# Image rounds of a fused transformer: spreading a norm's inverse deviations without diagonals

**Trace summary.** One profiled execution on the slowest core, in us unless ns is written; L12 is line 12 of the kernel. 1 busy time (PEld: TensorE's weight loads), 2 busy tenths in 40 slices (PEclk: granted clock), 3 DMA queues, 4 the chain that ended last, 5 costly groups with the idle time before them and its releaser, 6 DMA issues. The chain is left out here.

```text
span 4629.1 us, 135640 instructions
## 1 busy us (share of the span) xinstructions
PE 4065.8 (88%) x50498; PEld 3267.1 (71%) x50498; DVE 2870.9 (62%) x5184; ACT 2267.2 (49%) x4908; POOL 1898.1 (41%) x3632
## 2 busy tenths in 40 slices
PE   5899999999999999999999998679999998996666
PEld 4677777777777777777777776468888887885555
DVE  3566666666666666666666666365666665763555
ACT  2455655556556565665656555333333333332333
POOL 3365565655656556565555655321221211210000
PEclk7899999999999999999999999755555555555676
DMA  6556656465565655656556563232222232211221
GB/s 96 65 72 86 74 81 90 71 87 72 83 87 72 86 72 85 84 72 89 71 85 80 75 86 54 75 75 62 62 63 66 53 70 68 53 31 55 72 72 53
DMA packets 724089, 336.24 MB, mean 73 GB/s; under 512 B 570332, under 2 KB 663604, under 8 KB 723404
## 3 DMA queue, kind: packets, MB, share of 16 engines
q1 hardware_dynamic: 723788, 331.75, 45.8%
HBM read 197.34 MB, written 134.25 MB: 72 GB/s over the span
## 5 line engine op out<-in xcount | busy, mean ns | idle before, releaser
L1146 DVE TENSOR_TENSOR hs<-gl,P 128x544 f32<-128x544 f32 x512 | 368.3, 719 | 457.9 <-PE P L657 401.9
L1115 DVE TENSOR_REDUCE nmx<-P 91x3 f32<-91x816 f32 x512 | 512.8, 1002 | 186.0 <-PE P L532 164.4
L575 PE MATMUL P<-hs,w_s 128*128 128x272 f32 x2048 | 574.2, 404 | 0.0
L568 PE MATMUL P<-x,w_s 128*128 128x272 f32 x2048 | 565.9, 402 | 0.0
L913 ACT ACTIVATE gl<-P,vec_s 128x272 f32<-128x272 f32 x1024 | 435.8, 484 | 251.4 <-PE P L568 248.6
L1558 POOL TENSOR_TENSOR gram<-gram,mask_s 128x512 f32<-128x512 f32 x136 | 184.9, 1359 | 824.3 <-ACT gram L1483 824.2
L932 ACT ACTIVATE pT<-P 91x816 f32<-91x816 f32 x512 | 433.7, 847 | 57.9 <-PE P L547 47.1
L682 POOL TENSOR_TENSOR nparts<-nmx,ones_s 91x3 bf16<-91x3 f32 x512 | 106.3, 208 | 835.8 <-DVE nmx L1115 773.5
L568 PEld LDWEIGHTS P<-x,w_s 128*128 128x128 f32 x2048 | 360.9, 191 | 110.6 <-issue 38.7
L575 PEld LDWEIGHTS P<-hs,w_s 128*128 128x128 f32 x2048 | 351.1, 191 | 42.9
L1617 DVE TENSOR_TENSOR inv<-inv,tmp 128x62 f32<-128x62 f32 (+15 forms) x527 | 350.4, 665 | 22.9 <-issue 4.1
(11 more groups left out here) (206 smaller groups left out, 8665.3 us busy)
## 6 DMA issues: line engine op xcount, KB each, us to landing
kin<-feat_d SPq DMA_DIRECT2D x68, 768.0 KB, 8.7
feat_d<-feat SPq DMA_DIRECT2D x128, 318.5 KB
xb<-in_x SPq DMA_DIRECT2D x64, 429.0 KB, 9.7
qk_d<-parts SPq DMA_DIRECT2D x512, 51.0 KB
feat_d<-feat SPq DMA_DIRECT2D x64, 315.0 KB
qs<-qk_d SPq DMA_DIRECT2D x64, 204.0 KB, 4.5
ks<-qk_d SPq DMA_DIRECT2D x64, 204.0 KB, 4.7
rd<-read_d SPq DMA_DIRECT2D x192, 45.5 KB
```

The lines of the kernel that those rows point to most:

```text
L568: last = mm(P[:, 2 * (e % 2) + k, 0:L], w1_s[:, e, k * D:(k + 1) * D], x2[:, p, :], start=True, stop=True)
L575: last = mm(P[:, 7, 0:L], w2_s[:, e, k, :], hs[:, e, k, :], start=False, stop=(e == E1 - 1 and k == 1))
L1115: V.tensor_reduce(nmx[:, h % 2, :], P[0:RT, 0:2, 0:3 * HALF].rearrange("p a (t c) -> p t a c", t=3), AX.XY, ALU.max, negate=True).then_inc ...
L1146: V.tensor_tensor(hs[:, e, :, :], gl[:, e % 2, :, :], P[:, 4 + e % 2, 0:L].unsqueeze(1).to_broadcast([128, 2, L]), ALU.mult)\
```

**Old kernel.**

| what | value |
| --- | --- |
| median of 3 runs | 4617.69 us (4615.75 to 4626.77) |
| the profiled execution's own time | 4630.92 us |
| its span in the trace | 4629.1 us |
| TensorE busy | 4065.8 us, 88% |
| TensorE weight loads busy | 3267.1 us, 71% |
| VectorE busy | 2870.9 us, 62% |
| ScalarE busy | 2267.2 us, 49% |
| GpSimd busy | 1898.1 us, 41% |

**Task.**

```python
def _layernorm(x, axis=-1, eps=1e-05):
    m = jnp.mean(x, axis=axis, keepdims=True)
    v = jnp.var(x, axis=axis, keepdims=True)
    return (x - m) / jnp.sqrt(v + eps)
...
    h = _L0_tok_ref(x, L0_tok_W, L0_tok_b, L0_tok_cls_token, L0_tok_pos_emb)
    h = jnp.concatenate([h, txt], axis=1)
    h = h + _L0_attn_ref(_layernorm(h, axis=-1), ...)   # softmax attention, then a norm of its own
    h = h + _L0_ffn_ref(_layernorm(h, axis=-1), ...)    # 8 experts, the best 2 weighed per token
    h = h + _L1_attn_ref(_layernorm(h, axis=-1), ...)   # a recurrence over images
    h = h + _L1_ffn_ref(_layernorm(h, axis=-1), ...)    # 16 experts, one per image
```

**Modification.**

`spread` takes the column of inverse deviations itself as weights, repeated 128 times by a zero stride, and streams the 91x91 identity instead of the diagonal. The diagonal, its tile, its semaphore and the VectorE operations that wrote it are gone, and TensorE waits for `rstd_ready` where it waited for `diag_ready`. The last stage's norm keeps its diagonals.

```diff
@@ -140,7 +140,6 @@
         sq = sb("sq", [128, 2, L])
         sd = sb("sd", [RT, 2, 3])
         rstd = sb("rstd", [RT, 2, 3])
-        diag = sb("diag", [RT, 2, 3, RT])
         qkvT = sb("qkvT", [128, 3, L])
         parts = sb("parts", [128, 2, PARTS, L], bf16)
         left = sb("left", [128, 2, L])
@@ -265,7 +264,6 @@
                 self.var_mm = sem(name + "_var_mm")
                 self.sd_ready = sem(name + "_sd_ready")
                 self.rstd_ready = sem(name + "_rstd_ready")
-                self.diag_ready = sem(name + "_diag_ready")
                 self.bc_mm = sem(name + "_bc_mm")
                 self.ready = sem(name + "_ready")
 
@@ -415,7 +413,8 @@
             def spread(half, bank):
 
                 for t, s in TILES:
-                    last = mm(P[:, bank, s:s + RT], ones_s[0:RT, :], diag[:, half, t, :], start=True, stop=True)
+                    last = mm(P[:, bank, s:s + RT], rstd[:, half, t:t + 1].to_broadcast([RT, 128]), ident_s[0:RT, 0:RT],
+                              start=True, stop=True)
                 return last
 
             def tokens(b):
@@ -451,7 +450,7 @@
                     pe.wait_ge(y1_ready, i)
                     mean(6, y1[:, :]).then_inc(ln_y.mean_mm, 1)
                 elif k == 4 and begins:
-                    pe.wait_ge(ln_t.diag_ready, i + 3)
+                    pe.wait_ge(ln_t.rstd_ready, i + 3)
                     if ends:
                         pe.wait_ge(ln_y.centred, i)
                     spread(1, 6).then_inc(ln_t.bc_mm, 1)
@@ -480,7 +479,7 @@
                                   ident_h[0:RT, 0:RT], start=True, stop=True)
                     last.then_inc(comb_tr, 1)
                 elif k == 12 and ends:
-                    pe.wait_ge(ln_y.diag_ready, i)
+                    pe.wait_ge(ln_y.rstd_ready, i)
                     if there(i - 2):
                         pe.wait_ge(combT_ready, i - 1)
                     spread(0, 6).then_inc(ln_y.bc_mm, 1)
@@ -505,7 +504,7 @@
                         last = variance(half)
                     last.then_inc(ln_b.var_mm, 1)
                 elif k == 8 and which:
-                    pe.wait_ge(ln_b.diag_ready, i)
+                    pe.wait_ge(ln_b.rstd_ready, i)
                     for half in which:
                         last = spread(half, 6 + half)
                     last.then_inc(ln_b.bc_mm, 1)
@@ -958,12 +957,6 @@
 
                 return V.tensor_tensor(xc[:, half, :], src, P[:, bank, 0:L], ALU.subtract)
 
-            def spreadable(f):
-                shape = [RT, f.stop - f.start, 3, RT]
-                return V.tensor_tensor(diag[:, f, :, :],
-                                       ident_s[0:RT, 0:RT].unsqueeze(1).unsqueeze(1).to_broadcast(shape),
-                                       rstd[:, f, :].unsqueeze(3).to_broadcast(shape), ALU.mult)
-
             def scaled(half, bank, dst):
                 return V.tensor_tensor(dst, xc[:, half, :], P[:, bank, 0:L], ALU.mult)
 
@@ -997,9 +990,6 @@
                     dve.wait_ge(kept_ready, i * 2)
                     V.tensor_tensor(y1[:, :], P[:, 6, 0:L], xkept[:, 1 - p, :], ALU.add).then_inc(y1_ready, 1)
                 elif k == 3:
-                    if begins:
-                        dve.wait_ge(ln_t.rstd_ready, i + 3)
-                        spreadable(slice(1, 2)).then_inc(ln_t.diag_ready, 1)
                     if ends:
                         dve.wait_ge(ln_y.mean_mm, i)
                         dve.wait_ge(y1_ready, i)
@@ -1013,9 +1003,6 @@
                     rank_gates(1, b)
                 elif k == 6 and there(b):
                     rank_gates(2, b)
-                elif k == 11 and ends:
-                    dve.wait_ge(ln_y.rstd_ready, i)
-                    spreadable(slice(0, 1)).then_inc(ln_y.diag_ready, 1)
                 elif k == 13 and ends:
                     dve.wait_ge(ln_y.bc_mm, i)
                     scaled(0, 6, z1[:, :]).then_inc(ln_y.ready, 1)
@@ -1073,10 +1060,6 @@
                     if there(b):
                         last = centre(1, 7, h2[:, :])
                     last.then_inc(ln_b.centred, 1)
-                elif k == 6 and (routes or there(b)):
-                    which = halves(i - 1, b)
-                    dve.wait_ge(ln_b.rstd_ready, i)
-                    spreadable(slice(which[0], which[-1] + 1)).then_inc(ln_b.diag_ready, 1)
                 elif k == 8 and (routes or there(b)):
                     dve.wait_ge(ln_b.bc_mm, i)
                     if routes:
```

**Outcome.** The kernel now needs 1.6% less time.

The changed kernel takes 4545.2 us, the median of 4 runs (4540.4 to 4551.6), against 4619.3 us of the kernel before on the same chip. The ratio is 0.984, with a 95% interval of 0.982 to 0.986: 74 us, or 1.6%, faster.

What follows compares the result with a forecast made beforehand. The prediction took TensorE to bound the image rounds. Nearly all of 58.2 us of idle array plus some 2 us for late loads made about 60 us, from 4617.7 to 4558 us, range 4530 to 4604.

Steps and rivals of the forecast that it cites:

- TensorE sets the pace of the image rounds: Image rounds, 500 to 2900 us: TensorE busy 2240 of 2400 us at full clock, so only its gaps shorten a round.
- A lighter VectorE is worth nothing by itself: Removing 194 VectorE operations, 750 ns at the median, was claimed to gain only where TensorE waits for VectorE.
- TensorE's own work stays the same: Spread: matmuls keep their shape, 91x128 weights and 91 streamed columns; only the sides change, so TensorE's work was taken unchanged.
- The rival, that a zero stride loads slowly: Spread's 1536 weight loads, 0.118 us each, taking twice that: 181 us more, kernel about 4739 us; chance of slower 0.11.
- The double norm gives back its 0.78 us of idle array: Double norm's spread: column ready before the array falls idle, so nearly the whole 0.78 us wait goes in the round shown.
- The late loads are hidden, some 2 us in all: Norm ahead of the residual: only the weight load is late, by less than 0.78 us; late loads add some 2 us.
- The text norm's diagonal is early: Text norm: its diagonal was claimed to be early, unlike those of the double norm and the norm ahead of the residual.

**Why the prediction was right, and where it was too small.**

The prediction was 4558 us in a range of 4530 to 4604; the kernel takes 4545.2, faster, as forecast, by 74 us instead of 60.

**The cause.** The gain is TensorE's wait for the VectorE operation that stood between the inverse deviations and their spread. With the diagonals still written by VectorE but waited for by nobody, the kernel took 4550.3 us, ratio 0.985 to the kernel before, and a round of the images 43.44 us, exactly as without them; with the wait it took 44.67. With the operands swapped and the wait kept, it took 4621.3 us, ratio 0.9995. So removing the work and swapping the operands are worth nothing that can be measured, and removing the wait is worth the gain. It is made in 1.22 us of each round, 1.04 at the double norm's spread and 0.18 at that of the norm ahead of the residual.

**TensorE sets the pace of the image rounds: right.** It was busy for 93.3% of the steady stretch and is for 95.0% now, at the full granted clock in both.

**A lighter VectorE is worth nothing by itself: right.** VectorE is busy for 123 us less in the changed kernel. With those 123 us put back as diagonals that nobody reads, a round kept its 43.44 us, and the kernel's ratio to the one before was 0.985 (0.983 to 0.986) against 0.984 (0.982 to 0.986).

**TensorE's own work stays the same: right.** A load of the repeated column takes 190 ns at the median, one from a tile of ones took 192; twelve of them take 1.41 us either way when they had to wait. With the swap alone the kernel took 4621.3 us against 4623.3. The rival, that a zero stride loads slowly, would have made the kernel some 120 us slower, and nothing of it showed. The Trainium skill, in SBUF — State Buffer, section "Door 1: The DMA port swizzle", says that consecutive accesses to the same 16-byte line run at full bandwidth. The trace agrees, with 190 ns for one element per partition read 128 times over against 192 for neighbouring elements; as both ways of reading stay several times in a line, the two figures don't test what leaving it each time costs.

**The double norm gives back its 0.78 us of idle array: mis-sized.** This is the term that was too small. The prediction took the array's idle time ahead of this spread as what a round gains there. With the double norm's diagonal and its wait put back alone, a round grew by 1.04 us and the kernel took 4614.5 us. The idle time was counted from the recorded end of the matmul ahead (0.28 us long), but a matmul that waits for nothing starts 0.12 us after that one's start; that hid 0.16 us. And a burst held at its semaphore starts its first load and its first matmul together and needs 1.41 us until the next work starts, against 1.30 where the load runs ahead. The Trainium skill, in TensorE: Matmul & The Clock Gate, section "Back-to-back issue gap", says that in a stream of loads and matmuls the spacing is set by both, pipelined. The trace agrees: twelve loads of 190 ns and twelve matmuls of 275 ns pass in 1.43 and 1.47 us, not in their sum.

**The late loads are hidden, some 2 us in all: mis-sized.** Ahead of the residual norm's spread no idle array was shown, but its loads were 0.42 and 0.27 us late in alternate rounds, and from start to start the piece around it took 1.79 us on average, where it takes 1.61 without the wait. With that norm's diagonal put back alone, a round grew by 0.13 us, 7.0 us over 55 rounds, and the piece took 1.74 us. Even where the spread started no later, a held burst took 0.74 us instead of 0.64. The prediction took the load stream's wait (104.6 us in all) as hidden wherever the array was still recorded as busy. The truth lay between the two sums: 58.2 us for the array, 104.6 for the loads, 78.3 measured in the image rounds of the two profiles, 74 between the medians.

**The text norm's diagonal is early: right.** In the round looked at it was written at 1520.53 to 1521.28 and its spread started at 1522.64, 1.36 us later. The two other norms, put back one at a time, explain the round's gain without it.

**What to carry to other kernels.**

On a saturated engine, look for the operation of another engine that stands between two steps and only changes the form of a small operand; if the saturated engine can read it as it is, by a stride or by swapping its two operands, the hop is what is gained, not the other engine's work. Size such a gain from start to start of the same pieces of the engine's order, blocked and unblocked (here 2.47 and 1.42 us), because the idle time marked in a profile runs from a modelled end and leaves out what a burst loses by starting cold. Do it over several rounds: at the smaller of the two norms one round gave 0.25 us and its neighbour 0.10, and the mean was 0.18. In this kernel the gain lay between the array's idle sum (58.2 us) and the load stream's (104.6), at 1.3 times the lower.

**What the runs showed of the hardware.**

Weights from a single column, repeated 128 times by a zero stride, load in 190 ns (185 to 338), no slower than 128 neighbouring columns, over 1536 loads. That streaming an identity against them costs as much as streaming a diagonal against ones was expected; that it agrees to the last digit (1.41 and 1.57 us for twelve) was not.

A weight wait cost matmul time even where the array was recorded as busy throughout. With the loads 0.42 us late and no gap on the array, the next work on TensorE came 0.25 us later; with them 0.27 us late the burst started no later and still took 0.10 us more.

A VectorE operation on 91x48 elements (L1105 of the kernel before) took 0.63 or 0.87 us in the steady rounds and ended 0.04 us after a GpSimd operation (L718) in every one of them. In the last six rounds, in which that operation no longer runs, it took 0.17 to 0.18 us. What holds it until then no run here isolates.
